# Rank one-hots of a sort, built nine columns at a time by two-source compares and read by TensorE with a step of nine

## The chip, the cores and the metric

The kernel runs on one core of a Trainium2 chip. The metric is device time in microseconds of one execution, as the median of several runs. PE is the matrix engine (PEld its weight loads), DVE the vector engine, ACT the scalar engine, POOL the GpSimd engine, which also issues the indirect DMAs, and SP the queue of the plain DMAs.

## What is computed

A graph layer followed by a mixture of experts, on 3125 nodes of 256 features with 53125 edges. The change lies in the graph layer:

```
h    = layernorm(x) @ weight_l
agg  = segment_sum(edge_val[:, None] * h[edge_col], edge_row, 3125)   # 53125 edges
x    = x + agg + bias_l + layernorm(x) @ weight_r + bias_r
x    = x + ffn(layernorm(x))        # 8 experts, top 1, capacity
```

## The kernel before

Nodes lie in 25 blocks of 128. Edges lie as 125 partitions by 425 columns and are treated in 5 sweeps (`SC`) of 85 columns (`CC`). In each sweep the edges are sorted by the block of their destination, at most 512 (`CAP`) to a block, and then gathered and added.

**Ranks.** For a sweep DVE marks each edge's block (`block_hot`, L909), counts along the columns (L915), adds what the partitions before have (L922), and reduces to one rank an edge (`place_count`, L932): its slot, from 1, among the 512 of its block.

**Sort.** The sort is a matmul of one-hots: a column's 125 edges each have a row of 512, `at_rank`, that is one at the edge's rank, and a row of 150, `at_blk`, that holds six numbers of the edge (parts of source, destination and weight) at the place of its block. For each column PE multiplies the four 128-wide tiles of the first with the second (`sort_piece`, L697) and sums everything in four PSUM banks, `ps_sort`. A piece is 17 columns, done in two halves of 9 and 8 (`HALVES`); five pieces make a sweep. `record_rows` (L265) writes `at_blk` for a half in one instruction. `build_piece` (L942) writes `at_rank`: one `tensor_scalar` a column, which compares the constant 1..512 with the edge's rank, f16 in and bf16 out, and counts up `rank_ready` each time, so that PE can start on a column while DVE writes the next. There is one buffer a half: `sort_used` tells DVE (and POOL) that PE is done with the same half of the piece before.

**The first sort** stands alone: DVE writes all one-hots, POOL all records (L265 on POOL), PE sorts. **The four others** are woven into the sweep before: in an iteration DVE builds a piece (records too) and then adds five blocks (L980) and writes their weighted one-hots (L967); PE aggregates the five blocks (L720), then sorts the piece. When the last piece is sorted, `take_table` (L956 to L958) moves the table out of PSUM, and ACT can make the indices (L532) of the next sweep.

**Gathers.** POOL issues an indirect DMA of 128 rows of `h_rows` for each tile of 128 slots (L415), 490 in all, in a ring of 20 buffers. It waits for ACT's index of the block, and that for PE's aggregation of the block five earlier.

After the fifth sweep come routing and the experts, which the change does not touch. Before the first sort lie the layer norm and the projection of x (L1007, L986, L669), in which DVE also makes the constant `iota_rank` (L1032).

Of the kernel before, what the change touches and what calls it, by code (L numbers as in the profile page):

```python
# [26 lines left out]
P = 128  # L27
# [6 lines left out]
EP = 125  # L34
EC = N_EDGES // EP
SC = 5
CC = EC // SC
UN = 5
NG = NB // UN
PIECE = CC // NG  # L40
HALVES = ((0, (PIECE + 1) // 2), ((PIECE + 1) // 2, PIECE))
CAP = 512
NJ = CAP // P
SHORT = -(-NJ * LAST // P)
SHIFT = (NJ - SHORT) * P
REC = 6
ROUNDS = -(-(EP * CC + SHIFT) // CAP)
LW = NB * REC
# [14 lines left out]
def graph_moe(nc, x, src, dst, edge_weight, weight_l, bias_l, weight_r, bias_r,  # L63
              gate_w, gate_b, w1, b1, w2, b2, h_rows, norm_rows, out):
    f32, f32r, bf16, f16 = mybir.dt.float32, mybir.dt.float32r, mybir.dt.bfloat16, mybir.dt.float16
    i32, u32 = mybir.dt.int32, mybir.dt.uint32
    ALU = mybir.AluOpType
# [4 lines left out]
    def sb(name, shape, dt):  # L72
        return ctx.enter_context(nc.sbuf_tensor(name, shape, dt))
# [17 lines left out]
    with ctx:  # L91
# [8 lines left out]
        iota_node = sb("iota_node", [P, P], f32)  # L100
        iota_i = sb("iota_i", [P, max(CAP, ROWS_E)], i32)
        iota_rank = sb("iota_rank", [P, max(CAP, ROWS_E)], f16)
        rev = sb("rev", [P, N_EXP], f32)
        token1 = sb("token1", [P, NB], f32)
        valid = sb("valid", [P, NB], f32)
# [14 lines left out]
        late = region("late", 3 * KD * F_HID + KF * D)  # L120
# [1 line left out]
        w1_parts = placed("w1_parts", "late", KD * F_HID, 2 * KD * F_HID, f32r).rearrange(  # L122
            "p (i k f) -> p i k f", i=2, k=KD)
        w2_raw = late[:, 3 * KD * F_HID:]
        at_rank = late[0:EP, 0:PIECE * CAP // 2].bitcast(bf16).rearrange("p (c r) -> p c r", c=PIECE)
        at_blk = late[0:EP, PIECE * CAP // 2:PIECE * (CAP + LW) // 2].bitcast(bf16).rearrange(
            "p (c l) -> p c l", c=PIECE)

# [35 lines left out]
        e_w = sb("e_w", [EP, EC], f32)  # L164
        landed = sb("landed", [P, UN * NJ * D], f32)
        fetched = landed[:, 0:UN * NJ * D].rearrange("p (n d) -> p n d", d=D)
# [17 lines left out]
        rank = sb("rank", [EP, EC], f32)  # L184
# [25 lines left out]
        ps_sort = pb("ps_sort", [P, 4, 512])  # L210
# [52 lines left out]
        def record_rows(eng, s, g, c0, c1):  # L263

            return eng.tensor_tensor(  # L265
                at_blk[:, c0:c1, :].rearrange("p c (b i) -> p c b i", i=REC),
                in_blk[:, :].rearrange("p (b c) -> p c b", c=CC)[:, bass.ds(g * PIECE + c0, c1 - c0), :, None]
                .broadcast_to([EP, c1 - c0, NB, REC]),
                rec[:, bass.ds(s * CC + g * PIECE + c0, c1 - c0), None, :].broadcast_to([EP, c1 - c0, NB, REC]),
                ALU.mult)  # L270

        def more_rounds(eng, free, body):

# [83 lines left out]
        def _(pool):  # L357
# [41 lines left out]
            def rows(g):  # L399

                for c0, c1 in HALVES:
                    after(pool, S["sort_used"], 2 * g + (1 if c0 == 0 else 2))
# [240 lines left out]
        def _(pe):  # L643
# [47 lines left out]
            def sort_piece(Q, m):  # L691
                for i, (c0, c1) in enumerate(HALVES):
                    pe.wait_ge(Q["row_ready"], 2 * m + (i + 1))
                    for c in range(c0, c1):
                        pe.wait_ge(Q["rank_ready"], m * PIECE + (c + 1))
                        for j in range(NJ):
                            last = pe.matmul(ps_sort[:, j, 0:LW], lhsT=at_rank[:, c, j * P:(j + 1) * P],  # L697
                                             rhs=at_blk[:, c, :], start=False, stop=False)
                    last.then_inc(Q["sort_used"], 1)

# [121 lines left out]
            for t in range(NB + 2):  # L822
                g, u = t // UN, t % UN
# [70 lines left out]
        def _(dve):  # L894
# [13 lines left out]
            def block_hot(s):  # L908
                dve.tensor_tensor(blkT, blk[:, None, bass.ds(s * CC, CC)].broadcast_to([EP, NB, CC]),  # L909
                                  iota_block[0:EP, :, None].broadcast_to([EP, NB, CC]), ALU.is_equal)  # L910
                dve.drain()
# [7 lines left out]
            def place_count(s):  # L919

                dve.wait_ge(S["base_ready"], s + 1)
                dve.tensor_tensor(countT, countT, b(7)[0:EP, 0:NB, None].broadcast_to([EP, NB, CC]), ALU.add)  # L922
                dve.drain()

                dve.tensor_scalar(past[:, :], countT[:, NB - 1, :], float(SHORT * P), float(SHIFT),
                                  ALU.is_gt, ALU.mult)
                dve.drain()
                dve.tensor_tensor(countT[:, NB - 1, :], countT[:, NB - 1, :], past[:, :], ALU.add)
                dve.drain()
                dve.tensor_tensor(count[:, :], count[:, :], in_blk[:, :], ALU.mult)  # L930
                dve.drain()
                dve.tensor_reduce(rank[:, bass.ds(s * CC, CC)], count[:, :].rearrange("p (b c) -> p c b", c=CC),  # L932
                                  AX.X, ALU.add)
                dve.drain()

            def build_piece(Q, s, g, m, rows=True):
                for c0, c1 in HALVES:
                    dve.wait_ge(Q["sort_used"], 2 * m + (1 if c0 == 0 else 2))
                    if rows:
                        record_rows(dve, s, g, c0, c1).then_inc(Q["row_ready"], 1)  # L940
                    for c in range(c0, c1):
                        dve.tensor_scalar(at_rank[:, c, :], iota_rank[0:EP, 0:CAP],  # L942
                                          rank[:, bass.ds(s * CC + g * PIECE + c, 1)], None,
                                          ALU.is_equal).then_inc(Q["rank_ready"], 1)

            def take_table(Q, at, k):

# [77 lines left out]
            for i, (data, op, by) in enumerate(((e_src, ALU.logical_shift_right, 7), (e_src, ALU.bitwise_and, 127),  # L1025
                                                (e_dst, ALU.bitwise_and, HIGH), (e_dst, ALU.bitwise_and, LOW))):
                last = dve.tensor_scalar(e_bits[:, i, :], data[:, :], by, None, op)
# [2 lines left out]
            spread(1)  # L1030
            dve.wait_ge(S["const"], 1)
            dve.tensor_copy(iota_rank[:, :], iota_i[:, :])  # L1032
            dve.tensor_scalar(valid[:, :], token1[:, :], float(N_NODES), None, ALU.is_le)
            dve.tensor_scalar(token_i[:, 1, :], token_i[:, 0, :], HIGH, None, ALU.bitwise_and)
            dve.tensor_scalar(token_i[:, 2, :], token_i[:, 0, :], LOW, None, ALU.bitwise_and)
# [43 lines left out]
            def more(s, k):  # L1079

                with dve.If(s == 0):
                    dve.tensor_scalar(rank[:, :], rank[:, :], float(-CAP), None, ALU.add)
                    dve.drain()
                block_hot(s)
                with dve.Fori(0, NG) as g:
                    build_piece(R, s, g, k * NG + g)
                take_table(R, SC, k)
                with dve.Fori(0, NG) as g:
                    weighted_hot(R, g + SC * NG, k * NG + g)
                    add_blocks(R, k * NG + g, g)  # L1090

                for u in range(UN):
                    for j in range(NJ):
                        at = (SC - 1) * NG * UN * NJ + u * NJ + j
                        dve.tensor_scalar(hot[:, u * NJ + j, :], iota_node[:, :], t_src[:, at:at + 1],
                                          t_w[:, at:at + 1], ALU.is_equal, ALU.mult)
                dve.drain()
                dve.sem_inc(R["swept"], 1)
# [220 lines left out]
```

## Time and profile before

| | |
|---|---|
| three runs, median (lowest to highest) | 1058.3 us (1054.37 to 1065.11) |
| span of the profiled execution | 1055.1 us |
| mean granted PE clock | 0.846 |
| first sort's first matmul, first gather, last gather starts | 62.8, 114.6, 779.0 us |
| busy: PE, DVE, POOL, ACT | 71%, 70%, 69%, 19% |

The profiled execution is one of its own. Its page gives the span, from the first to the last instruction, and no other time for it; the median of the runs lies 3.2 us above the span, the lowest run 0.7 below. Busy shares are means over stages that have different limits. The span falls into four: up to 62 us the projection, to 111 the first sort, to 780 the gathers, then the experts. Start and duration are in microseconds from the span's start unless a column says ns. In a timeline, "x34" is a run of 34 like instructions merged into one row, with the time that they cover together; the square brackets hold the idle time of the engine ahead of it and what ended it.

### The profile page before, as it was taken

The numbers are of one execution on the slowest core, as the hardware profiler recorded it, in microseconds if no ns is written. First come the engines' busy times: TensorE is split into PE (matmuls) and PEld (weight loads), VectorE is DVE, ScalarE is ACT, GpSimd is POOL, SyncE is SP. The second block draws the span as 40 slices with busy tenths as digits, with TensorE's granted clock in tenths as the row PEclk, the third lists the DMA queues.
The fourth block names the chain that finished last, engine by engine and source line by source line (L and its number), as shares of the span: only waits on it lengthen the run. The fifth ranks groups of instructions, "written<-read, shape, count | busy, mean of one in ns | idle before, by whom it ended". The sixth has DMA issues, their size and how long they took to land. (4 is left out here: it accounts for less than half of the span.)

```text
span 1055.1 us, 15742 instructions
## 1 busy us (share of the span) xinstructions
PE 750.7 (71%) x4649; PEld 624.1 (59%) x4649; DVE 739.6 (70%) x1735; ACT 204.2 (19%) x443; POOL 730.6 (69%) x609
## 2 busy tenths in 40 slices
PE   2765479888477774676747668668772998888883
PEld 1655357666365653564635546456662888777873
DVE  5977788556875586865778556457754588888883
ACT  2510100000000000000000000122222555555540
POOL 4347577777877787777788777777744467777763
PEclk9888689999787686878967889688775899899997
DMA  5220133333233323333322333655532343344410
GB/s 167 76 90 2 45 96 97 99 102 96 85 100 99 102 82 95 94 102 101 94 83 83 99 99 103 187 156 153 157 115 69 118 126 91 96 118 110 118 18 6
DMA packets 54510, 103.70 MB, mean 98 GB/s; under 512 B 11096, under 2 KB 35592, under 8 KB 54344
## 3 DMA queue, kind: packets, MB, share of 16 engines
q0 software_dynamic: 29536, 71.23, 24.4%
q1 hardware_dynamic: 24648, 31.72, 9.4%
q8 instruction: 21, 0.34, 0.1%
q10 hardware_dynamic: 288, 0.26, 0.1%
q14 instruction: 17, 0.14, 0.0%
HBM read 90.65 MB, written 13.76 MB: 99 GB/s over the span
## 5 line engine op out<-in xcount | busy, mean ns | idle before, releaser
L415 POOL DMA_INDIRECT landed<-h_rows,idx x490 | 516.5, 1054 | 158.5 <-issue 141.0
L720 PE MATMUL bank<-landed,early 128*128 128x256 f32 x980 | 306.0, 468 | 164.4 <-DMA landed<-h_rows,idx 107.9
L720 PEld LDWEIGHTS bank<-landed,early 128*128 128x128 f32 x980 | 215.9, 231 | 233.6 <-issue 108.3
L980 DVE TENSOR_TENSOR nodes<-nodes,bank 128x256 f32<-128x256 f32 (+1 forms) x125 | 52.0, 416 | 178.7 <-PE bank L720 178.4
L697 PE MATMUL ps_sort<-late 125*128 125x150 bf16 x1700 | 138.5, 247 | 37.6 <-DVE late L942 22.9
L697 PEld LDWEIGHTS ps_sort<-late 125*128 125x128 bf16 x1700 | 129.3, 107 | 49.5 <-DVE late L942 21.2
L942 DVE TENSOR_SCALAR late<-iota_rank,rank 125x512 bf16<-125x512 f16 x425 | 138.0, 396 | 14.0 <-PE ps_sort L697 14.0
L967 DVE TENSOR_SCALAR early<-iota_node,t_src,t_w 128x128 f32<-128x128 f32 x500 | 140.1, 356 | 0.2 <-issue 0.2
L532 ACT ACTIVATE idx<-t_dst 128x4 uint32 (+1 forms) x125 | 25.6, 205 | 576.3 <-PE bank L720 576.3
L437 POOL TENSOR_TENSOR w_parts<-late,w_parts 128x2048 fp32r<-128x2048 f32 x8 | 36.9, 4612 | 65.3 <-ACT w_parts L586 51.9
L265 DVE TENSOR_TENSOR late<-steps 125x1350 bf16 (+3 forms) x40 | 59.2, 1479 | 18.4 <-PE ps_sort L697 17.2
L469 POOL DMA_INDIRECT out_dram<-nodes,row_to x32 | 54.2, 1695 | 25.6 <-DVE nodes L1253 17.9
L265 POOL TENSOR_TENSOR late<-steps 125x1350 bf16 (+1 forms) x10 | 40.7, 4086 | 44.2 <-PE ps_sort L697 32.8
L1263 DVE TENSOR_TENSOR hid<-early,hid 128x490 fp32r<-128x490 f32 x64 | 42.2, 661 | 10.4 <-ACT early L623 10.2
L452 POOL DMA_INDIRECT landed<-norm_rows,row_from x32 | 33.1, 1036 | 14.7 <-issue 7.4
L840 PE MATMUL bank<-xnT,w_parts 128*128 128x490 f32 x64 | 29.1, 454 | 17.2 <-ACT early L623 17.2
L1253 DVE COPY_PREDICATED nodes<-early,fills 128x512 f32<-128x512 int32 x48 | 36.0, 751 | 4.3 <-issue 0.5
L840 PE MATMUL bank<-w_parts_nodes,hid 128*128 128x256 f32 x128 | 37.1, 290 | 1.2 <-DVE hid L1263 1.1
L840 PE MATMUL bank<-w_parts_steps,hid 128*128 128x256 f32 x128 | 36.8, 287 | 0.9 <-DVE hid L1263 0.8
L841 PE MATMUL bank<-w_parts_nodes,hid 128*128 128x256 f32 x128 | 36.2, 283 | 0.0
L842 PE MATMUL bank<-w_parts_nodes,hid 128*128 128x256 f32 x128 | 36.2, 283 | 0.0
L841 PE MATMUL bank<-w_parts_steps,hid 128*128 128x256 f32 x128 | 35.9, 281 | 0.0
(185 smaller groups left out, 1208.8 us busy)
## 6 DMA issues: line engine op xcount, KB each, us to landing
late<-in_L_ffn_w_dram SPq DMA_DIRECT2D x16, 1024.0 KB, 5.5
landed<-h_rows,idx POOLq DMA_INDIRECT x490
h_rows<-early SPq DMA_DIRECT2D x5, 640.0 KB, 3.3
norm_rows<-early SPq DMA_DIRECT2D x5, 640.0 KB, 3.4
nodes<-in_x_dram SPq DMA_DIRECT2D x4, 640.0 KB, 12.8
out_dram<-nodes SPq DMA_DIRECT2D x4, 640.0 KB
b_all<-in_L_ffn_b_dram SPq DMA_DIRECT2D x1, 1024.0 KB, 6.1
nodes<-in_x_dram SPq DMA_DIRECT2D x1, 512.0 KB
```

What stands on the lines that cost most here:

```text
L265: return eng.tensor_tensor(at_blk[:, c0:c1, :].rearrange("p c (b i) -> p c b i", i=REC), in_blk[:, :].rearrange("p (b c) -> p c b", c=CC)[ ...
L415: pool.indirect_dma_start(fetched[:, u * NJ + j, :], None, h_rows, bass.IndirectOffsetOnAxis(ap=idx[:, u, j:j + 1], axis=0)).then_inc(Q["f ...
L437: pool.tensor_tensor(w1_parts[:, 1, :, :].rearrange("p k f -> p (k f)"), w1_raw, w1_parts[:, 0, :, :].rearrange("p k f -> p (k f)").bitcas ...
L469: pool.indirect_dma_start(out, bass.IndirectOffsetOnAxis(ap=row_to[0:rows, s, t:t + 1], axis=0), z_sb[0:rows, t, :], None, bounds_check=N_ ...
L697: last = pe.matmul(ps_sort[:, j, 0:LW], lhsT=at_rank[:, c, j * P:(j + 1) * P], rhs=at_blk[:, c, :], start=False, stop=False)
L720: last = pe.matmul(b(AG[u])[:, 0:D], lhsT=hot[:, u * NJ + j, :], rhs=fetched[:, u * NJ + j, :], start=(j == 0 and not own), stop=(j == til ...
L840: pe.matmul(outp, lhsT=left(0), rhs=right(0), start=first, stop=False)
L841: pe.matmul(outp, lhsT=left(0), rhs=right(1), start=False, stop=False)
L942: dve.tensor_scalar(at_rank[:, c, :], iota_rank[0:EP, 0:CAP], rank[:, bass.ds(s * CC + g * PIECE + c, 1)], None, ALU.is_equal).then_inc(Q[ ...
L967: dve.tensor_scalar(hot[:, u * NJ + j, :], iota_node[:, :], t_src[:, bass.ds(at, 1)], t_w[:, bass.ds(at, 1)], ALU.is_equal, ALU.mult).then ...
L980: dve.tensor_tensor(acc[:, g * UN + u, :], acc[:, g * UN + u, :], b(AG[u])[:, 0:D], ALU.add).then_inc(Q["acc_added"], 1)
L1263: dve.tensor_tensor(hid[:, 1, f, 0:EVEN], full[:, f % 2, 0:EVEN], hid[:, 0, f, 0:EVEN].bitcast(f32), ALU.subtract).then_inc(S["hid_split"], 1)
```

## The change

Instead of one compare a column, a half's one-hots are made by four compares, one for each tile of 128 ranks. Each covers 128 ranks by 9 (or 8) columns, with the column as the innermost dimension, and has two tensor inputs in SBUF: `wide_rank`, a constant that holds each of 1..128 nine times, and `rank_of`, the ranks of the sweep less 128 j for tile j, as f16 and cut off at 1024, read with a step of nothing over the 128 ranks. `at_rank` becomes f16. PE reads the 128 weights of a column with a step of nine elements (eight in the second half), and waits for a whole half of one-hots. `rank_of` is made once a sweep by four small `tensor_scalar`; `wide_rank` once, by a copy of 1152 elements from int32.

```diff
+WIDE = HALVES[0][1]
+FAR_RANK = 1024.0
+        wide_rank = sb("wide_rank", [P, P * WIDE], f16)
+        rank_of = sb("rank_of", [EP, NJ, CC], f16)
-        at_rank = late[0:EP, 0:PIECE * CAP // 2].bitcast(bf16).rearrange("p (c r) -> p c r", c=PIECE)
+        at_rank = late[0:EP, 0:PIECE * CAP // 2].bitcast(f16)
+        def rank_hot(c0, c1):
+            return at_rank[:, c0 * CAP:c1 * CAP].rearrange("p (j r c) -> p j r c", j=NJ, c=c1 - c0)
             def sort_piece(Q, m):
                 for i, (c0, c1) in enumerate(HALVES):
                     pe.wait_ge(Q["row_ready"], 2 * m + (i + 1))
+                    pe.wait_ge(Q["rank_ready"], 2 * m + (i + 1))
                     for c in range(c0, c1):
-                        pe.wait_ge(Q["rank_ready"], m * PIECE + (c + 1))
                         for j in range(NJ):
-                            last = pe.matmul(ps_sort[:, j, 0:LW], lhsT=at_rank[:, c, j * P:(j + 1) * P],
+                            last = pe.matmul(ps_sort[:, j, 0:LW], lhsT=rank_hot(c0, c1)[:, j, :, c - c0],
                                              rhs=at_blk[:, c, :], start=False, stop=False)
+            def ranks_by_tile(s):          # at the end of place_count
+                for j in range(NJ):
+                    dve.tensor_scalar(rank_of[:, j, :], rank[:, bass.ds(s * CC, CC)], float(-P * j), FAR_RANK,
+                                      ALU.add, ALU.min)
+                dve.drain()
             def build_piece(Q, s, g, m, rows=True):
...
-                    for c in range(c0, c1):
-                        dve.tensor_scalar(at_rank[:, c, :], iota_rank[0:EP, 0:CAP],
-                                          rank[:, bass.ds(s * CC + g * PIECE + c, 1)], None,
-                                          ALU.is_equal).then_inc(Q["rank_ready"], 1)
+                    n = c1 - c0
+                    for j in range(NJ):
+                        last = dve.tensor_tensor(
+                            rank_hot(c0, c1)[:, j], wide_rank[0:EP, :].rearrange("p (r c) -> p r c", c=WIDE)[:, :, 0:n],
+                            rank_of[:, j, None, bass.ds(g * PIECE + c0, n)].broadcast_to([EP, P, n]), ALU.is_equal)
+                    last.then_inc(Q["rank_ready"], 1)
             dve.tensor_copy(iota_rank[:, :], iota_i[:, :])
+            dve.tensor_copy(wide_rank[:, :].rearrange("p (r c) -> p r c", c=WIDE),
+                            iota_i[:, 0:P, None].broadcast_to([P, P, WIDE]))
```

`ranks_by_tile` is also called in `more`, the rounds for blocks of more than 512 edges in a sweep, of which this input has none.

## Rows read from the trace of the kernel before

**Rows 1.** The page's costliest groups: busy us, mean ns, idle before, releaser.

```profile
L415 POOL DMA_INDIRECT landed<-h_rows,idx x490 | 516.5, 1054 | 158.5 <-issue 141.0
L697 PEld LDWEIGHTS ps_sort<-late 125*128 125x128 bf16 x1700 | 129.3, 107 | 49.5 <-DVE late L942 21.2
L720 PEld LDWEIGHTS bank<-landed,early 128*128 128x128 f32 x980 | 215.9, 231 | 233.6 <-issue 108.3
```

**Rows 2.** Line L415: durations min/median/max, first and last start; POOL's waits: total, times, longest.

```profile
L415 POOL DMA_INDIRECT landed<-h_rows,idx x490: 942/946/4297, 114.6 to 779.0; - x164
...
POOL landed L415 <- issue: 141.0, 463, 0.3
POOL landed L415 <- ACT idx L532: 17.4, 27, 9.5
```

**Rows 3.** Timeline of the first sort: start, us covered, engine, line.

```profile
62.31 9.01 DVE L942 TENSOR_SCALAR late<-iota_rank,rank 125x512 bf16<-125x512 f16 x34
62.80 4.62 PE L697 MATMUL ps_sort<-late 125*128 125x150 bf16 x68 [3.40 <-DVE late L942]
65.69 10.80 POOL L265 TENSOR_TENSOR late<-steps 125x1350 bf16 x2 [24.84 <-PE ps_sort L697]
74.05 6.45 PE L697 MATMUL ps_sort<-late 125*128 125x150 bf16 x68 [6.63 <-POOL late L265]
78.44 13.86 DVE L942 TENSOR_SCALAR late<-iota_rank,rank 125x512 bf16<-125x512 f16 x34 [7.12 <-PE ps_sort L697]
78.77 5.51 POOL L265 TENSOR_TENSOR late<-steps 125x1350 bf16 x2 [2.29 <-PE ps_sort L697]
...
95.00 6.23 PE L697 MATMUL ps_sort<-late 125*128 125x150 bf16 x68 [5.05 <-POOL late L265]
...
105.24 5.44 PE L697 MATMUL ps_sort<-late 125*128 125x150 bf16 x56 [1.72 <-DVE late L942]
```

**Rows 4.** Timeline of one piece in a sweep: DVE and POOL.

```profile
151.32 1.55 DVE L265 TENSOR_TENSOR late<-steps 125x1350 bf16<-125x1350 bf16 x1
152.02 1.67 POOL L415 DMA_INDIRECT landed<-h_rows,idx  x1 [0.30 <-issue]
152.79 2.78 DVE L942 TENSOR_SCALAR late<-iota_rank,rank 125x512 bf16<-125x512 f16 x9
...
154.00 0.95 POOL L415 DMA_INDIRECT landed<-h_rows,idx  x1 [0.30 <-issue]
...
156.50 1.22 POOL L415 DMA_INDIRECT landed<-h_rows,idx  x1 [0.30 <-issue]
```

**Rows 5.** Timeline of the stage before the first sort: DVE and POOL.

```profile
31.14 4.59 DVE L915 TENSOR_TENSOR_SCAN steps<-run,steps 125x2125 f32<-125x2125 bf16 x1
31.62 9.23 POOL L265 TENSOR_TENSOR late<-steps 125x1350 bf16 x2 [11.44 <-DVEq L911]
```

**Rows 6.** Groups by form, DVE: busy us, mean ns of one.

```profile
L265 DVE TENSOR_TENSOR late<-steps 125x1200 bf16 x12 | 16.7, 1395 | 0.0
L1171 DVE TENSOR_TENSOR entries<-hot_e,entry 128x200 bf16<-128x200 bf16 x5 | 1.8, 357 | 0.0
```

**Rows 7.** Stretches: PE, PEld, DVE, ACT, POOL busy, granted clock, DMA, GB/s.

```profile
74.00:78.00 4.00, 3.95 (x33) 3.95 (x34) 0.00 (x0) 0.00 (x0) 2.48 (x1) 0.51 0.00 0
95.00:99.00 4.00, 4.00 (x37) 4.00 (x38) 0.00 (x0) 0.00 (x0) 2.42 (x1) 0.58 0.00 0
```

**Rows 8.** Timeline of the turn from the first woven sweep to the next.

```profile
230.09 8.16 PE L697 MATMUL ps_sort<-late 125*128 125x150 bf16 x104
233.48 1.57 DVE L265 TENSOR_TENSOR late<-steps 125x1350 bf16<-125x1350 bf16 x1 [1.56 <-PE ps_sort L697]
239.48 2.53 PE L697 MATMUL ps_sort<-late 125*128 125x150 bf16 x32 [1.23 <-DVE late L942]
245.85 0.21 ACT L532 ACTIVATE idx<-t_dst 128x4 uint32 x1 [14.91 <-PE bank L720]
248.95 0.95 POOL L415 DMA_INDIRECT landed<-h_rows,idx  x1 [0.30 <-issue]
```

## Prediction: the sum, the rivals and the range

> **What bounds the kernel now.** I read the page's list of costliest groups first, then the waits of the gathers, then the timeline of the first sort with the granted clock beside it, then one piece and one turn of a sweep.
>
> The list names the work that the change touches, 17 x 25 rank one-hots on DVE (L942), the 1700 matmuls that read them (L697) and the records beside them (L265), but its longest item is none of these: it is the 490 gathers that POOL issues (L415), 516.5 us busy [rows 1]. Their waits [rows 2] decide most of the argument: 463 of 490 begin 0.30 us after the one before, for no reason but issue, and the other 27 lose 17.4 us, of which one wait of 9.5 is the first gather's and the rest is 0.3 each. So from 114.6 to 779.0 us, where the first and the last start [rows 2], POOL never waits for data; 490 x (0.946 + 0.30) = 611 us, and the mean of 1.054 against the median of 0.946 adds 53 us of stalls inside gathers. In that stretch faster DVE or PE work is worth nothing; only three things count: when the first gather starts, how long gathers are held up, and whether indices come late.
>
> The first gather needs the first table, and that the first sort. In its timeline [rows 3] PE sorts 68 matmuls, idles 6.63 us, sorts, idles: odd halves wait for POOL's records, which wait for DVE (below). This 48 us stretch is exposed in full.
>
> Of the stalls inside gathers, the rows of one piece [rows 4] show the source. A gather started at 152.02, inside L265 (151.32 to 152.87), takes 1.67 us and ends 0.82 after L265 does; during nine L942 in a row gathers take 0.95. So DVE work with two SBUF inputs holds a gather that starts under it, work with one doesn't.
>
> **The change, part by part.**
>
> *Setup.* One more copy, 128x1152 int32 to f16, in DVE's chain. It takes 1.35 us at the pace of one element a clock and 0.75 at two (slope and fixed part below); nothing, if a wait of DVE takes it up. I take +0.8.
>
> *Ranks by tile.* Four tensor_scalar on 125x85, by the same slope 0.24 us each and 0.16 from start to start, and a drain: +0.75 on the path once; in the four sweeps it lies in DVE's slack.
>
> *The compares.* 17 L942 per piece go; 8 tensor_tensor come, of 1152 and 1024 elements. No row has a two-source operation on 16-bit operands of step one. From two-source work that has a step of nothing on one side, 200 elements in 357 ns and 1200 in 1395 [rows 6], the slope is 1.038 ns and the fixed part 149 ns, and a follower starts 0.08 before the end [rows 4]. Upper bound: 1.27 us a compare of nine columns, 1.13 of eight. Lower bound: L942's own pace, 34 in 9.01 us, 0.265 per 512 elements [rows 3], gives 0.60 and 0.53. I take two elements a clock, half the slope: 0.67 and 0.60, nearest to L942, whose operands have the same size and step. Four take 2.7 and 2.4 us; nine and eight L942 take 2.4 and 2.1 at that pace, nine take 2.78 with gathers in the way [rows 4]. So DVE gains nothing. The Trainium skill (Vector Engine (DVE) Microarchitecture Reference, 5.1) has two-source work on 16-bit operands of step one at two elements a clock, pairs spanning rows of odd length; no run shows it yet, and by it the sum is the one I take.
>
> *The coarser hand-over.* PE gets a half when all four compares are done, no longer column by column. What is queued behind that wait is the half's 32 or 36 matmuls, and behind them the release on which DVE's compares and POOL's records two halves on wait. In the four sweeps a piece is built while PE aggregates, long before it is sorted, so only the last piece of a sweep feels it (Turns). In the first sort nothing covers it. There POOL's records and DVE's one-hots exclude each other: POOL at 65.69 lasts 10.80 for two whose like elsewhere took 5.5, waiting until the 34 L942 ended at 71.3 [rows 3], which leaves (10.8 - 5.6) / 2 = 2.6 us for one undisturbed; at 78.44 DVE is the one that is held. Work with two inputs excludes too: POOL at 31.62 takes 9.23 for two beside a scan that ends at 35.7 [rows 5]. So per two halves the chain stays: DVE 2.7 + 2.4, records 2.6, then PE's odd half, in either order of DVE and POOL. PE is slow in it: after 5.05 or 6.63 us of idling the granted clock is 0.58 and 0.51 (near 1.2 GHz of 2.4), 33 matmuls in 3.95 us [rows 7], so 4.3 us for 36. Period: 0.3 + 2.7 + 2.4 + 2.6 + 4.3 = 12.3. Chain: DVE starts at 62.31 + 0.8 + 0.75 = 63.9; PE at 63.9 + 3 x 0.67 + 0.75 + 0.15 = 66.8 (idle since 62.80 - 3.40 = 59.4, so slow), done with the half at 71.1; the third half starts 8.0 later at 79.2 (74.05 before); three periods of 12.3 bring the ninth to 116.1, its 4.3 and the tenth's 2.2 to 122.6. Before: 105.24 + 5.44 = 110.7 [rows 3]. **+11.9.** Where most is lost: before, PE started the first half after one L942, and the fifth and the ninth while DVE still built. If PE is at the full clock for odd halves, 5 x 1.8 less: +2.9.
>
> *Gathers.* 20 pieces now have eight two-source compares each. Let a compare or L265 release a gather at R: the next gather starts at R + 0.82 + 0.305 = R + 1.125. With steps of 0.67 the compare in flight ends at R + 1.33, which holds it 0.08 (what is left less 0.125); likewise once more, and 0.07 under the second L265, where 0.27 were lost before (1.22 for 0.95 in [rows 4]). With steps of 0.60 a compare starts at R + 1.124: a coin toss between nothing and 0.55. So 0.24 or 0.8 a piece for 0.27: -0.6 to +10.6, middle **+5**.
>
> *PE's step of nine.* LDWEIGHTS of 128 columns takes 0.107 now [rows 1], hidden under the matmul. No row reads weights with a step. Lower bound nothing; upper bound the fp32 load, 0.231 [rows 1]. I take nothing, the nearest in type. The Trainium skill (SBUF — State Buffer, Door 1) speaks against the change: lines are 16 bytes and an access that crosses to a new one pays; a step of 18 bytes does so at each column. The rival below has its time; no row shows it.
>
> *Turns.* At a sweep's end the next index is ready at 246.06, its gather starts at 248.95: slack 2.9 [rows 8]. The last piece: DVE from 233.48, 1.5 + 2.7 + 1.3 + 2.4, ends at 241.4 as before; PE's 32 matmuls then take 2.2 to 3.0, ending 243.6 to 244.4 for 242.0. 1.6 to 2.4 late is within 2.9: nothing.
>
> Sum: 11.9 + 5 = +17. On the profiled span 1055.1 that is 1072; the median of the runs lies 3.2 above, so **1075 us**.
>
> **Rivals.**
> 1. *Strided weights are slow* (0.22). At 0.14 us a matmul, twice the 0.068 (4.62 / 68) of [rows 3]: first sort +5; at a turn two pieces take 19 us from 230.1, PE ends at 249.1, 4.2 beyond the slack, four times 17: 1097. At 0.231: a period is 15.7, +17, and the turn 16.6 late, +66: 1158 (0.08 of the 0.22). For: nothing in the trace. Against: loads have room under the matmul.
> 2. *Compares starve the gathers* (0.07). The chain L265, four compares, L265, four compares is never released: 7.8 us, 6.4 more per piece, x 20 = 128: about 1198. For: the 34 L942 held POOL's records to their end. Against: L265 let a gather go at its end though L942 followed with no gap [rows 4]; but L942 is one-source.
> 3. *One element a clock* (0.05). Eight compares take 9.6 us for 5.1: 2.4 more before the first half, 4.6 in each of four intervals, +21. With steps of 1.13 a gather started at R + 1.125 falls under the compare begun at R + 1.05 and loses 1.0, twice a piece: +38 for the +5 above. At a turn PE ends 6.1 late, 3.2 beyond the slack, less at later ones: +8. In all 1137. For: L265, two-source too, runs so, but with a step of nothing on one side. Against: the step of one here.
> 4. *Faster* (0.10): DVE and POOL don't exclude each other when DVE's work is two-source, as it writes like L265. Place: the first sort. Third half at 74.1, PE hardly idles and keeps its clock, periods 0.35 + 2.55 + 0.1 + 2.45 = 5.45: end at 95.1, -15.6, with +5: 1048. It decides once records take 2.6 us each while compares run. Against: the scan beside POOL's records [rows 5].
> 5. *PE keeps the full clock at odd halves* (0.12): first sort +2.9, gathers -0.6 to +5: 1061 to 1066, within 1%. For: at 62.80, after 3.40 us of idling, 68 matmuls took 4.62, which is the full clock [rows 3]. Against: the idling here is about 6 us, more than the 5.05 after which it was slow.
>
> **How the numbers follow.** The forecast has 0.44, its own range 1066 to 1082. About 1% is what a measurement can tell from no change. Faster: rival 4, 0.10. Same: rival 5 and the low edge of the forecast, 0.24. Slower: the rest, 0.66. The range 1046 to 1128 leaves out the slow end of rival 1, rivals 2 and 3: 0.20.
>
> **What would show it.** Compares of 0.75 and 0.68 us, 1.35 if rival 3. First sort's last matmul near 122, first gather near 126; granted clock near 0.5 at each odd half; POOL's records 5 us or more when they start under compares, 2.6 in rival 4. Gathers' mean 1.04 to 1.08; over 1.3 is rival 2. L697 in a warm stretch at 68 ns a matmul; otherwise rival 1. A gather after the first that waits over 0.3 us for ACT's idx breaks the turn's step. The forecast is wrong at root if the gathers stop being back to back.

## The result, and the profile after

| | before | after |
|---|---|---|
| median of the runs, us | 1057.8 (1054.4 to 1065.1) | 1104.1 (1100.5 to 1106.2) |
| ratio to before | | 1.042, interval 1.037 to 1.048 |
| span of the profiled execution, us | 1055.1 | 1102.0 |
| first gather starts, us | 114.6 | 127.5 |
| last gather starts, us | 779.0 | 826.5 |
| gathers' busy time, us | 516.5 | 550.9 |

The kernel is slower by 46 us; 17 were forecast. The span grew by 46.9. Of that, 13.0 lie ahead of the first gather and 34.4 inside the gathers: together 47.4, and the last gather starts 47.5 later. Behind it nothing changed. Each of these figures is of one profiled execution; in five more, of runs below with the same code up to there, the first gather starts at 127.5 to 129.6.

The page's costliest groups, which answer to [rows 1] (busy us, mean ns, idle before, releaser):

```profile
L423 POOL DMA_INDIRECT landed<-h_rows,idx x490 | 550.9, 1124 | 161.6 <-issue 139.3
L705 PEld LDWEIGHTS ps_sort<-late 125*128 125x128 f16 x1700 | 144.2, 148 | 72.2 <-issue 70.7
```

And the gathers' own line, as in [rows 2] (durations min/median/max in ns, first and last start, then what their engine waited for):

```profile
L423 POOL DMA_INDIRECT landed<-h_rows,idx x490: 942/947/9347, 127.5 to 826.5; - x164
...
  issue: 139.3, 457
  ACT idx L540: 22.3, 33
```

The median gather still takes 0.947 us, but the longest took 9.3, where the longest of before was 4.3. The waits grew by 3.1 in all, which is the first gather's (12.6 for 9.5). So POOL still goes through its gathers back to back, and the time is inside some of them. 490 x (1.124 - 0.947) = 87 us of stalls stand against 53.

Timeline of the first piece that is built in a woven sweep, and the start of the second (start, us covered, engine, line):

```profile
163.95 1.10 DVE L985 TENSOR_SCALAR early<-iota_node,t_src,t_w 128x128 f32<-128x128 f32 x4
164.97 1.55 DVE L269 TENSOR_TENSOR late<-steps 125x1350 bf16<-125x1350 bf16 x1
165.07 9.32 POOL L423 DMA_INDIRECT landed<-h_rows,idx  x1 [0.30 <-issue]
166.45 3.02 DVE L959 TENSOR_TENSOR late<-wide_rank,rank_of 125x1152 f16<-125x1152 f16 x4
169.39 1.40 DVE L269 TENSOR_TENSOR late<-steps 125x1200 bf16<-125x1200 bf16 x1
...
170.71 2.88 DVE L959 TENSOR_TENSOR late<-wide_rank,rank_of 125x1024 f16<-125x1024 f16 x4
...
174.63 1.57 DVE L269 TENSOR_TENSOR late<-steps 125x1350 bf16 x1 [0.43 <-issue]
174.69 2.32 POOL L423 DMA_INDIRECT landed<-h_rows,idx  x1 [0.30 <-issue]
...
176.12 3.03 DVE L959 TENSOR_TENSOR late<-wide_rank,rank_of 125x1152 f16<-125x1152 f16 x4
...
177.32 1.17 POOL L423 DMA_INDIRECT landed<-h_rows,idx  x1 [0.30 <-issue]
```

The gather of 165.07 ends at 174.39, and the last of the ten two-source instructions at 173.59: it was held through all ten and let go 0.80 after the last. Four such gathers, one in each woven sweep, last 9.32, 9.33, 9.35 and 9.33 us, 8.4 each over the 0.946 of a gather that nothing holds: 33.5 in all. That is what these four pieces lose, and not what they lose more than before. Summed in both traces, a piece taken from its first records to its last one-hot, the gathers' time over 0.946 grew from 7.2 to 33.5 us in the four pieces, +26.3, and from 17.9 to 26.9 in the 16 others, +9.0; outside the pieces it fell from 27.9 to 26.9. Together +34.4.

In the next piece, made of the same instructions, a gather is let go at the end of each: that of 174.69 ends 0.81 after L269 does (176.20), that of 177.32 0.82 after the second compare (176.12 + 0.735 + 0.81 = 177.67). In the first case DVE goes from L985 into the chain without a pause (L985 ends at 165.05, after L269 has started); in the second it was idle for 0.43 ahead of it. All 16 pieces in which each end lets a gather go have such a pause ahead, without any `drain`: 0.40 to 0.43 us in four, 0.89 to 1.94 in twelve, where DVE waits for PE.

The trace of before has the same thing once, in the first piece of the fourth woven sweep, behind L967 and with no pause:

```profile
558.16 1.55 DVE L265 TENSOR_TENSOR late<-steps 125x1350 bf16<-125x1350 bf16 x1
558.34 3.87 POOL L415 DMA_INDIRECT landed<-h_rows,idx  x1 [0.30 <-issue]
559.63 2.45 DVE L942 TENSOR_SCALAR late<-iota_rank,rank 125x512 bf16<-125x512 f16 x9
```

The gather was not let go at L265's end (559.71) but at 562.21, 0.13 after the end of the ninth L942 (562.08); L942 has one source. In the three like pieces of before it was let go behind L265, as in [rows 4]. So one-source compares hold a gather too, though not each time.

Timeline of the first sort, which answers to [rows 3]:

```profile
62.56 5.82 DVE L959 TENSOR_TENSOR late<-wide_rank,rank_of 125x1152 f16<-125x1152 f16 x8
65.73 6.95 PE L705 MATMUL ps_sort<-late 125*128 125x150 bf16 x68 [6.85 <-DVE late L959]
70.45 10.80 DVE L959 TENSOR_TENSOR late<-wide_rank,rank_of 125x1152 f16<-125x1152 f16 x8 [2.07 <-PE ps_sort L705]
70.78 6.27 POOL L269 TENSOR_TENSOR late<-steps 125x1350 bf16 x2 [29.62 <-PE ps_sort L705]
78.61 7.30 PE L705 MATMUL ps_sort<-late 125*128 125x150 bf16 x68 [5.93 <-DVE late L959]
...
91.49 6.06 PE L705 MATMUL ps_sort<-late 125*128 125x150 bf16 x68 [5.58 <-DVE late L959]
...
103.59 6.80 PE L705 MATMUL ps_sort<-late 125*128 125x150 bf16 x68 [6.03 <-DVE late L959]
...
116.50 7.15 PE L705 MATMUL ps_sort<-late 125*128 125x150 bf16 x68 [6.11 <-DVE late L959]
```

Its stretches with the granted clock (the number behind POOL's), as in [rows 7]:

```profile
65.70:68.00 2.30, 2.27 (x19) 2.30 (x20) 2.30 (x4) 0.00 (x0) 0.00 (x0) 0.50 0.00 0
...
78.60:85.90 7.30, 7.29 (x68) 7.17 (x68) 5.22 (x6) 0.00 (x0) 2.23 (x1) 0.61 0.00 0
```

All five pieces now run by one pattern: PE waits about 6 us for a half, and sorts that half at half speed (in the third piece the clock comes back within it). The periods are 12.9, 12.9, 12.1 and 12.9 where 12.3 was forecast, and the last matmul ends at 123.65 (forecast 122.6; before 110.7).

The compares by form (busy us, mean ns of one):

```profile
L959 DVE TENSOR_TENSOR late<-wide_rank,rank_of 125x1152 f16<-125x1152 f16 x100 | 95.5, 1017 | 7.5 <-PE ps_sort L705 7.5
L959 DVE TENSOR_TENSOR late<-wide_rank,rank_of 125x1024 f16<-125x1024 f16 x100 | 72.0, 781 | 0.0
```

The first mean holds the times in which POOL had the turn. Undisturbed, a compare of nine columns is recorded with 0.81 us, and from start to start takes 0.735. Those of eight come in two kinds, 50 each: 0.75 us and 0.669 from start to start, or 0.81 and 0.73. The shorter ones are those whose slice of `rank_of` begins at an even element, the longer ones those where it begins at an odd one.

### The profile page after: what moved, and what is told of

Its sections match the earlier page's. It is cut to its first block and busy times, and to the rows that moved or that the text cites. A ratio compares the mean times of both kernels' runs of the same rounds, so it can differ in the third digit from the quotient of the medians.

```text
span 1102.0 us, 15033 instructions
## 1 busy us (share of the span) xinstructions
PE 765.6 (69%) x4649; PEld 640.5 (58%) x4649; DVE 773.9 (70%) x1531; ACT 204.0 (19%) x443; POOL 759.2 (69%) x609
## 5 line engine op out<-in xcount | busy, mean ns | idle before, releaser
L423 POOL DMA_INDIRECT landed<-h_rows,idx x490 | 550.9, 1124 | 161.6 <-issue 139.3
L728 PE MATMUL bank<-landed,early 128*128 128x256 f32 x980 | 315.7, 480 | 166.2 <-DMA landed<-h_rows,idx 126.7
L728 PEld LDWEIGHTS bank<-landed,early 128*128 128x128 f32 x980 | 222.3, 237 | 239.3 <-issue 113.7
L705 PE MATMUL ps_sort<-late 125*128 125x150 bf16 x1700 | 146.5, 258 | 66.1 <-DVE late L959 66.1
L705 PEld LDWEIGHTS ps_sort<-late 125*128 125x128 f16 x1700 | 144.2, 148 | 72.2 <-issue 70.7
L959 DVE TENSOR_TENSOR late<-wide_rank,rank_of 125x1152 f16<-125x1152 f16 (+1 forms) x200 | 167.1, 899 | 7.5 <-PE ps_sort L705 7.5
L985 DVE TENSOR_SCALAR early<-iota_node,t_src,t_w 128x128 f32<-128x128 f32 x500 | 140.5, 358 | 0.2 <-issue 0.2
L269 POOL TENSOR_TENSOR late<-steps 125x1350 bf16 (+1 forms) x10 | 34.3, 3449 | 60.4 <-PE ps_sort L705 48.7
L269 DVE TENSOR_TENSOR late<-steps 125x1350 bf16 (+3 forms) x40 | 59.3, 1484 | 18.6 <-PE ps_sort L705 17.4
L460 POOL DMA_INDIRECT landed<-norm_rows,row_from x32 | 32.8, 1024 | 15.0 <-issue 6.8
L1271 DVE TENSOR_SCALAR early<-nodes 128x512 int32<-128x512 f32 x16 | 39.7, 2479 | 0.0
L848 PE MATMUL bank<-xnT,w_parts 128*128 128x490 f32 x64 | 27.9, 436 | 16.8 <-ACT early L631 16.8
L848 PE MATMUL bank<-w_parts_steps,hid 128*128 128x256 f32 x128 | 36.7, 287 | 0.9 <-DVE hid L1284 0.8
## 6 DMA issues: line engine op xcount, KB each, us to landing
nodes<-in_x_dram SPq DMA_DIRECT2D x4, 640.0 KB, 12.9
```

The lines of the kernel that those rows point to most:

```text
L269: return eng.tensor_tensor(at_blk[:, c0:c1, :].rearrange("p c (b i) -> p c b i", i=REC), in_blk[:, :].rearrange("p (b c) -> p c b", c=CC)[ ...
L423: pool.indirect_dma_start(fetched[:, u * NJ + j, :], None, h_rows, bass.IndirectOffsetOnAxis(ap=idx[:, u, j:j + 1], axis=0)).then_inc(Q["f ...
L705: last = pe.matmul(ps_sort[:, j, 0:LW], lhsT=rank_hot(c0, c1)[:, j, :, c - c0], rhs=at_blk[:, c, :], start=False, stop=False)
L728: last = pe.matmul(b(AG[u])[:, 0:D], lhsT=hot[:, u * NJ + j, :], rhs=fetched[:, u * NJ + j, :], start=(j == 0 and not own), stop=(j == til ...
L848: pe.matmul(outp, lhsT=left(0), rhs=right(0), start=first, stop=False)
L959: last = dve.tensor_tensor(rank_hot(c0, c1)[:, j], wide_rank[0:EP, :].rearrange("p (r c) -> p r c", c=WIDE)[:, :, 0:n], rank_of[:, j, None ...
```

## The experiments

Theory A: a chain of DVE instructions with two SBUF inputs that follows earlier DVE work with no pause holds a gather to the chain's end; after a pause each instruction's end lets it go. Theory B: what matters is that the first piece's code stands outside a loop. Theory P: it is the phase, since the four gathers started within 0.1 us of the chain's start. The `drain` in the edits is there only for the pause that it makes on DVE (0.31 us in the first run below). Line numbers shift a little with the edits: L269 and L423 are L270 and L424 in one run.

**One drain ahead of the first piece.**

```diff
                 add_and_next(n0, 0, range(2, UN))
+                dve.drain()
                 build_piece(S, s + 1, 0, n0 + NG)
```

> The first piece of each woven sweep gets one drain of DVE ahead of its records (L269), nothing between its ten instructions. Theory A (a gather is held for a whole chain only where DVE runs into the chain without a pause, as here from L985 at 165.053 into L269 at 164.974): the four gathers of 9.3 us become 2.3 or less, 4 x 7 = 28 us less, about 1074 to 1078. Theory B (what holds it is that nothing separates the compares): no change, four gathers of 9.3 us, 1102 to 1106. Rival C (the 34 us come from all 20 pieces alike): no change.

Measured: 1072.5 us, ratio to before 1.015 (1.010 to 1.020), 31.6 us less than after. The gathers are busy for 519.3 us, 31.6 less; in the four first pieces they now lose 4.7 us for 33.5. Timeline of the same piece, DVE and POOL:

```profile
164.95 1.10 DVE L985 TENSOR_SCALAR early<-iota_node,t_src,t_w 128x128 f32<-128x128 f32 x4
166.36 1.56 DVE L269 TENSOR_TENSOR late<-steps 125x1350 bf16<-125x1350 bf16 x1 [0.31 <-issue]
...
167.32 1.43 POOL L423 DMA_INDIRECT landed<-h_rows,idx  x1 [0.30 <-issue]
...
169.05 1.17 POOL L423 DMA_INDIRECT landed<-h_rows,idx  x1 [0.30 <-issue]
```

A pause of 0.31 us, and the gathers get in at the end of each instruction. As theory A has it. The phase moved too, though: the gather starts 0.96 after L269, so this run alone doesn't rule out P.

**Drains between the compares of that piece, none ahead.**

```diff
+                        if apart and j < NJ - 1:
+                            dve.drain()
...
-                build_piece(S, s + 1, 0, n0 + NG)
+                build_piece(S, s + 1, 0, n0 + NG, apart=True)
```

> The first piece of each woven sweep gets a drain between its compares (six in all), none ahead of them. Theories A and B both expect the gather to be let go at the first drain, about 2.4 us after the start of the records plus 0.8: four gathers near 3.2 us in place of 9.3, 24 to 28 us less, about 1076 to 1080. Rival C (all 20 pieces alike): within 2 us of the changed kernel, 1104.

Measured: 1087.9 us, ratio 1.028 (1.024 to 1.033); gathers busy 532.9. The timeline:

```profile
166.51 1.55 DVE L269 TENSOR_TENSOR late<-steps 125x1350 bf16<-125x1350 bf16 x1
166.53 3.08 POOL L423 DMA_INDIRECT landed<-h_rows,idx  x1 [0.30 <-issue]
...
167.99 3.51 DVE L959 TENSOR_TENSOR late<-wide_rank,rank_of 125x1152 f16<-125x1152 f16 x4
...
169.92 1.50 POOL L423 DMA_INDIRECT landed<-h_rows,idx  x1 [0.30 <-issue]
171.72 1.91 POOL L423 DMA_INDIRECT landed<-h_rows,idx  x1 [0.30 <-issue]
```

The gather ends at 169.61, 0.81 after the first compare (167.99 + 0.81 = 168.80), where the first pause is: not at L269's end, which no pause precedes, and not at the chain's. This is the sharpest look at the mechanism: the first pause lets it go. It started 0.02 after L269, with the phase of the long ones, so phase alone doesn't hold it 9 us. Its size missed what I expected: the next four gathers of the piece are held as well, 0.3 to 1.0 each, 13.6 us more gather time in all than with the one drain ahead.

**The first piece in a loop of one round.**

```diff
-                build_piece(S, s + 1, 0, n0 + NG)
+                with dve.Fori(0, 1) as g:
+                    build_piece(S, s + 1, g, n0 + NG + g)
```

> The first piece of each woven sweep is built in a loop of one trip, so that its addresses come from registers and DVE's queue does register work between the compares, as in the pieces in the middle of a sweep. Theory B (register work between compares lets a gather in): the four gathers of 9.3 us go, about 1076. Theory A (a pause ahead of the chain decides): also shorter if the loop's set-up makes a pause ahead of L269, otherwise unchanged at 1104; the rows of DVE ahead of L269 tell which. Rival C: 1104.

Measured: 1098.1 us, ratio 1.036 (1.030 to 1.042); gathers busy 546.7. The timeline:

```profile
165.97 1.17 DVE L985 TENSOR_SCALAR early<-iota_node,t_src,t_w 128x128 f32<-128x128 f32 x4
167.06 1.55 DVE L269 TENSOR_TENSOR late<-steps 125x1350 bf16<-125x1350 bf16 x1
167.07 9.40 POOL L423 DMA_INDIRECT landed<-h_rows,idx  x1 [0.30 <-issue]
```

The loop's own instructions made no pause (L985 ends at 167.14), and the long gathers stayed, at 9.1 to 9.4 us in the four sweeps. Theory B falls: inside a loop or not, the chain without a pause holds.

**Two small one-source instructions ahead, without a pause.** They shift the chain against the gathers.

```diff
+                for i in range(2):
+                    dve.tensor_scalar(spare[:, i, :], rank[:, bass.ds(0, CC)], 0.0, None, ALU.mult)
                 build_piece(S, s + 1, 0, n0 + NG)
```

> The changed kernel with two small one-source instructions of DVE (85 elements, about 0.16 us apart) ahead of the first piece of each woven sweep, writing to a spare tile: the ten instructions start some 0.33 us later, still with no pause ahead of them. The drain ahead took the stall away but moved the chain against the gathers as well. Theory A (a pause ahead of the chain is what saves the gathers): a gather that starts inside the chain is held to its end all the same, four gathers of 8 us or more, 1098 to 1106. Theory P (only a gather that starts within 0.1 us after the records does is held to the end, the place and not the pause decides): the next gather starts 1.0 us into the records and is let go at their end, 4 x 7 us less, 1071 to 1078.

Measured: 1099.9 us, ratio 1.041 (1.036 to 1.046); gathers busy 546.8. The timeline:

```profile
165.41 0.32 DVE L1090 TENSOR_SCALAR spare<-rank 125x85 f32<-125x85 f32 x2
165.66 1.55 DVE L270 TENSOR_TENSOR late<-steps 125x1350 bf16<-125x1350 bf16 x1
...
166.65 8.43 POOL L424 DMA_INDIRECT landed<-h_rows,idx  x1 [0.30 <-issue]
```

This gather started 0.99 after the record did, about the phase of the run with one drain ahead (0.96), and was held for 8.43 us instead of 1.43. In the four sweeps the starts are 0.99, 0.51, -0.03 and 0.01 from the record's, the gathers 8.43, 8.91, 9.45 and 9.41: each held to the end of the chain, wherever it began. Theory P falls, and A stands: in the six profiled executions that have this chain with no pause in or ahead of it, the long gather is there in all 24 places, 8.4 to 9.5 us.

**The first sort as before, the rest as changed.** `build_first` and `sort_first` are the old one-hots and the old order of PE, for the first table only.

```diff
-                sort_piece(S, g)
+                sort_first(g)
...
-                build_piece(S, 0, g, g, rows=False)
+                build_first(g)
```

> The changed kernel with the first sort alone as before (one compare a column with one source, handed over column by column, weights read with a step of one); the four woven sweeps are as changed. If the loss is 13 us in the first sort and 34 in the gathers of the woven sweeps, and the two add: 1104 - 13 = 1091, the gathers' mean 1124 ns as in the changed kernel. If part of the gathers' loss came from the later start: less of it, under 1085.

Measured: 1087.3 us, ratio 1.028 (1.023 to 1.034); first gather at 115.9 us, gathers still busy 549.9. By the medians the first sort is worth 16.8 of the 46 us and the four chains 31.6 (the run with one drain ahead), 48.4 in all for 46.3. By the traces the last gather starts 12.7 and 30.6 us earlier, 43.3 in all for 47.5. The two sums lie on either side of the whole, so within some 4 us the two losses are separate.

**PE's step of nine alone.** Behind the first sort, five blocks of 68 extra matmuls with weights of 125x128 f16 and 150 columns, at steps of 9, 1, 8, 2 and 9 elements; the work is added where PE idled.

```diff
+            def steps_apart(step):
+                return wide_rank[0:EP, 0:P * step].rearrange("p (r c) -> p r c", c=step)[:, :, 0]
+
+            for i in range(68):
+                pe.matmul(b(6)[:, 0:LW], lhsT=steps_apart(9), rhs=zero_bf[0:EP, 0:LW], start=True, stop=True)
```

> The changed kernel with five blocks of 68 extra matmuls (125x128 f16 weights, 150 columns) on PE after the first sort, weights read with a step of 9, 1, 8, 2 and 9 elements; they add only work and are there for their own duration. If a step costs nothing: all blocks but the first, which may be at the half clock, take 68 x 0.068 = 4.6 us. If an access to a new 16-byte line pays: steps of 8 and 9 take longer than 1 and 2, up to 68 x 0.23 = 15.7 us. The weight load in the sort, 148 ns mean for 107 before, says that something is paid; whether it shows in the pace of a matmul is what this run tells. The whole is longer by at most the extra work, 25 to 60 us.

Measured: 1104.0 us in one run, span 1102.2. Timeline of the first three blocks (steps 9, 1, 8):

```profile
126.67 4.61 PE L760 MATMUL bank<-zero_bf,wide_rank 125*128 125x150 bf16 x68 [0.40 <-ACT b_cols L535]
131.12 4.58 PE L762 MATMUL bank<-zero_bf,wide_rank 125*128 125x150 bf16 x68
135.54 4.61 PE L764 MATMUL bank<-zero_bf,wide_rank 125*128 125x150 bf16 x68
```

And the weight loads of the same blocks (ns, min/median/max):

```profile
L760 PEld LDWEIGHTS bank<-zero_bf,wide_rank x68: 137/138/160, 126.6 to 131.0; 125*128 125x128 f16 x68
L762 PEld LDWEIGHTS bank<-zero_bf,wide_rank x68: 97/98/98, 131.1 to 135.4; 125*128 125x128 f16 x68
L764 PEld LDWEIGHTS bank<-zero_bf,wide_rank x68: 142/144/148, 135.5 to 139.9; 125*128 125x128 f16 x68
```

A load at a step of 9 is recorded with 138 ns, at 1 with 98, but the pace is the same at both: from 131.12 to 135.54 is 65 ns a matmul at step 1, from 126.67 to 131.12 is 65 at step 9. The five blocks are 22 us of PE's work, and the total is that of after. Rival 1 falls, and with it the whole of its 22 in 100. At a step of 18 bytes the direction of the Trainium skill's rule (SBUF — State Buffer, Door 1) does show in the load's record, and not in the time, as the load lies under the matmul.

**Hand-over tile by tile.** DVE counts each compare, and PE sorts a half tile by tile.

```diff
-                    for c in range(c0, c1):
-                        for j in range(NJ):
+                    for j in range(NJ):
+                        pe.wait_ge(Q["rank_ready"], 2 * NJ * m + (NJ * i + j + 1))
+                        for c in range(c0, c1):
...
                     for j in range(NJ):
-                        last = dve.tensor_tensor(
+                        dve.tensor_tensor(
...
+                            ).then_inc(Q["rank_ready"], 1)
```

> The changed kernel with a finer hand-over: each compare counts up rank_ready, and PE sorts a half by tile of 128 ranks, nine (or eight) columns inside, so it starts after the first compare of a half. If the coarse hand-over is what lengthens the first sort (from DVE's first one-hot to PE's last sort matmul 61.1 us for 48.4 before): PE's first half starts 2.2 us earlier, and in the four later rounds up to three of four tiles are sorted while DVE is held by POOL's records; 5 to 10 us less, 1094 to 1099. If DVE's exclusion by POOL's records is what sets it: 2 us less at most, 1102. The four long gathers stay.

Measured: 1099.3 us, ratio 1.036 (1.030 to 1.043). The interval overlaps that of after (1.037 to 1.048), so the total alone decides nothing. In the trace the first gather starts at 121.8, 5.7 earlier than after, so nearly half of the first sort's 13.0 came from the coarser hand-over. The gathers are busy 3.0 longer, for which I have no cause.

**The kernel before with a drain ahead of the one-hots of each half in the first sort.** If chains without a pause hold POOL's records too, as the 10.80 and the 9.6 us for two records of before suggest, a pause should help a kernel that has nothing of the change.

```diff
                     dve.wait_ge(Q["sort_used"], 2 * m + (1 if c0 == 0 else 2))
+                    if not rows:
+                        dve.drain()
```

> The kernel before with one drain of DVE ahead of the one-hots of each half in the first sort, nothing else. Theory A says that POOL's instructions wait as long as DVE runs without a pause: the records that lasted 8.3 and 7.1 us get in at the next half, at most 2.3 us after they are asked for, end 3 to 5 us sooner, and as PE waits for them twice, 6 to 9 us less: 1048 to 1051. If a drain is not a pause for POOL: ten drains of 0.1 us, no change.

Measured: 1051.9 us, ratio 0.994 (0.992 to 0.997): 0.6% under the kernel before, a small gain but clear of its interval. The first gather starts at 110.24 for 114.6. POOL's records in the first sort, one row of before and then this run:

```profile
87.83 9.59 POOL L265 TENSOR_TENSOR late<-steps 125x1350 bf16 x2 [3.55 <-PE ps_sort L697]
...
67.66 5.40 POOL L265 TENSOR_TENSOR late<-steps 125x1350 bf16 x2 [25.96 <-PE ps_sort L697]
76.93 5.36 POOL L265 TENSOR_TENSOR late<-steps 125x1350 bf16 x2 [3.87 <-PE ps_sort L697]
85.14 2.78 POOL L265 TENSOR_TENSOR late<-steps 125x1350 bf16 x1 [2.85 <-PE ps_sort L697]
```

None of the eight takes more than 2.9 us any longer; in before two of them took 8.3 and 7.1.

**All of it mended, and the best parts together.** The first is the hand-over by tile with a drain ahead of the first woven piece and ahead of each half of the first sort; the second the first sort as before with its drains, and the changed sweeps with the drain ahead. The edit shown is that of the second.

```diff
 def build_first(g):
     ...
+                    dve.drain()
...
                 add_and_next(n0, 0, range(2, UN))
+                dve.drain()
                 build_piece(S, s + 1, 0, n0 + NG)
```

> The changed kernel with all three menders: a drain ahead of the first piece of each woven sweep, the hand-over by tile of 128 ranks, and a drain of DVE ahead of the compares of each half in the first sort. The first should give 31 us (as measured alone), the finer hand-over 6 (its first gather started 5.7 us earlier), the pauses let POOL's records in: about 1064 without them, 1060 if they give 4. If the two-source compares cost nothing beyond these: the same as the kernel before, 1056 to 1062.

> The first sort as before with a drain ahead of each half's one-hots (as in the run that was faster than before), the woven sweeps as changed with a drain ahead of their first piece. If the woven two-source compares cost the gathers nothing once the chain has a pause ahead: equal to the kernel before with pauses, 1050 to 1055. If each piece still costs a few tenths of a us more of held gathers: 3 to 8 us more, 1055 to 1060.

Measured: 1068.0 us, ratio 1.008 (1.006 to 1.011), and 1059.8, ratio 1.000 (0.997 to 1.002). The first missed what I expected: its first gather starts at 119.1, 8.9 behind the 110.24 of before with pauses. Timeline of its first sort:

```profile
64.74 6.34 PE L705 MATMUL ps_sort<-late 125*128 125x150 bf16 x68 [4.69 <-DVE late L961]
69.28 6.24 POOL L269 TENSOR_TENSOR late<-steps 125x1350 bf16 x2 [28.08 <-PE ps_sort L705]
73.28 0.79 PE L705 MATMUL ps_sort<-late 125*128 125x150 bf16 x9 [2.21 <-DVE late L961]
76.26 6.93 PE L705 MATMUL ps_sort<-late 125*128 125x150 bf16 x59 [2.18 <-DVE late L961]
```

PE sorts nine matmuls and waits 2.2 us for the second compare, which stands behind POOL's record. The second run shows what the changed sweeps cost once chain and first sort are out of it: against before with pauses the gathers are busy 523.0 us for 518.4, 4.6 more, and the ratio is 1.000 for 0.994. No version with the two-source compares beats its counterpart without them.

## Why the forecast missed

The direction held, but the size is far off: +46 for +17. That the time lies within the range is luck, as the range reached that far for rival 1, whose weight loads cost nothing.

- **Gathers** is the step that failed. It said: "Let a compare or L265 release a gather at R", and went on as if each instruction did. It took +5 and +34 came. In 16 of 20 pieces they do release, but cost +9.0 there; with every piece released, the 20 cost 2.8 us (one drain ahead, against before) or 4.6 (the two kernels with pauses), so +5 and its range of -0.6 to +10.6 are fair for that part. A compare costs a bit more than I gave, since a step of 0.735 lets the next gather wait 0.2 and not 0.08; which gathers fall under L269 shifts the sum by some us from run to run. In 4 pieces the ten instructions follow L985 with no pause and release at the end alone: 33.5 us for the 7.2 of before, +26.3. That is rival 2, in the pieces that no pause precedes: it had 7 in 100 and a price for all 20 pieces or none. I set it aside because L265 let a gather go with L942 behind it, and wrote in the same sentence that L942 has one source. What I should have asked is which pieces follow DVE work without a pause; in the trace of before L265 starts at 151.32 with L967 ending at 151.39, and the middle case of four pieces priced at 4 x 6.4 = 26 was there to be worked out. The rule ahead of it was wrong as well: "work with one doesn't" came from one piece, and in another of the same trace nine one-source L942 held a gather for 3.87 us (558.34, above).
- **Setup** and **Ranks by tile**: the copy takes 0.75 us, as at two elements a clock. Whether it delays anything isn't shown: the reduction that makes the ranks (L932, after the change L940) starts at 57.39 and 57.55 in the two executions without the copy and at 57.02 to 59.56 in ten with it. From there to the first one-hot it is 5.54 us for 4.92, so ranks by tile cost 0.62 for 0.75. The first compare starts at 62.56, where I had 63.9.
- **The compares**: two elements a clock, as forecast. Against the shorter ones of eight columns, 128 elements more cost 0.735 - 0.669 = 0.066 us from start to start, 0.52 ns each, half the 1.038 of the forecast, which came from [rows 6]. The longer ones of eight columns take 0.06 more, which I did not foresee. The fixed part was too small: 0.81 - 1152 x 0.00052 = 0.21 us, and not 0.149, so 0.735 a step where I took 0.67. Rival 3 falls. The Trainium skill's rule that two sources of 16-bit elements at a step of one go at two elements a clock (Vector Engine (DVE) Microarchitecture Reference, 5.1) and the trace agree, rows of nine included.
- **The coarser hand-over**: periods of 12.1 to 12.9 for 12.3, the granted clock 0.50 at the start of odd halves, +13.0 for +11.9. The start was 1.3 us earlier than forecast, and the compares' longer steps took 8 x 0.067 = 0.5 back in each of four periods. Rival 4 falls, though not by the sign I gave for it: the records take 3.1 to 3.2 each (6.3 for two) and not 5 or more, as POOL gets in after one compare. But they hold the compares, 10.8 for eight that take 5.8 alone, and the periods are 12 to 13 us, not 5.45. Rival 5 falls, as PE did not keep its clock.
- **PE's step of nine**: nothing, as forecast, by its own run.
- **Turns**: nothing, as forecast. The waits for ACT's indices after the first are 22.3 - 12.6 = 9.7 us in 32 times, 0.3 each, the same as in [rows 2]. The slack at the first turn went from 2.9 to 0.8 us.

With the one drain the kernel stands at 1072.5, 15.1 over the 1057.3 of the runs of before beside it, where the sum had +17.

What stays open: whether the pause itself lets a gather in, or how many instructions stand ready behind the one that runs; no run here parts the two. One-source chains are not understood either. Under nine L942 gathers mostly take 0.95 ([rows 4]), but with no pause ahead one was held to their end in one of four pieces of before (3.87 us) and in one of four of before with pauses in the first sort (3.34 us, at 147.70). In the 32 pieces of these two kernels that follow a pause it never happened. The same instructions held POOL's records until pauses stood ahead of them.

## What to carry to other kernels

When an operation that reads one SBUF operand is replaced by one that reads two, count not only its time but how long DVE now runs such instructions in one piece, and what stands ahead of the first: where DMA issues of POOL are the bound, as here, a chain with no pause ahead can hold one for its whole length. A drain at its head was cheap: four of 0.3 us on DVE took 31.6 us off the whole. Look at the longest single instructions of the bounding engine and not only at its mean or median, in the trace of before too: one gather of 3.87 us there showed the hold. And where a step of a forecast rests on "each one releases", price the case in which only the last does, in some of the places too.

## What I had not expected of the hardware

- The hold: the same ten instructions let gathers of 1.0 to 2.3 us through after a pause of 0.43, and held one for 9.3 without it.
- One-source compares held a gather as well, but in two of eight places alike: 3.87 and 3.34 us for 1.6 to 2.2.
- A compare with rows of eight takes 0.73 us for 0.669 where its slice of `rank_of` begins at an odd f16 element; with rows of nine there is no difference.
- A drain helped the kernel before, too: POOL's records fell from 10.80 and 9.6 us for two to at most 5.4 when a pause stood ahead of DVE's one-source chains, 4.3 us off the start of the first gather.
- Weight loads at steps of 8 and 9 f16 elements are recorded with 138 to 144 ns for the 98 at a step of 1, and steps of 2 with 98; the pace of 65 ns a matmul doesn't move.
